# Weight units of the fourth expert in the residual's buffer, conversions and loads of an expert layer reordered

## The edit

The fourth expert's units go to room 2 (the residual's buffer) instead of room 0, the fifth's to room 0, and the seventh's and eighth's change places. ScalarE converts the high parts of 13 units ahead of the blocks and VectorE the low parts of 12. SyncE loads the fourth expert and one unit of the fifth after the residual's store has landed, ahead of the store of the gathered rows; the remaining loads wait until the first two gathers have landed. Unit 3's low part is written earlier, unit 4's after the routing. The clearing of the gather buffers `xs` moves from VectorE to GpSimd. TensorE reads the next block's expert registers, and waits for its units, ahead of `down` of the block before.

```diff
 UNITS = 3 * NE
-UNIT_ROOM = [0, 0, 1, 0, 2, 1, 0, 2]
-READY_UNITS = 11
+UNIT_ROOM = [0, 0, 1, 2, 0, 1, 2, 0]
+READY_HIGH, READY_LOW = 13, 12
 
 
 def units_beside(i):
 
-    first = READY_UNITS + 2 * i
+    first = READY_LOW + 2 * i
     return [n for n in (first, first + 1) if n < UNITS]
...
             sp.dma_start(out[:, NT, :], h_last[:, :]).then_inc(base_out, 16)
-            unit_loads_of(3, (0, 1))
+            sp.wait_ge(base_out, 48)
+            sp.wait_ge(x_ready, 2 * B)
+            unit_loads_of(3)
+            unit_loads_of(4, (0,))
             rows = x_rows.rearrange("(b l) w -> l b w", b=B)
             sp.wait_ge(gates_ready, 1)
             sp.wait_ge(xlow_ready, B // 2 + 1)
             for lt in range(2):
                 sp.dma_start(rows[P * lt:P * lt + P], xr[:, B * lt:B * lt + B, :]).then_inc(x_out, 16)
             sp.dma_start(rows[NT], xr[0:B, 2 * B, :]).then_inc(x_out, 16)
-            unit_loads_of(3, (2,))
-            sp.wait_ge(base_out, 48)
             sp.sem_inc(landed, 1)
-            for e in range(4, NE):
+            sp.wait_ge(xs_in[1], 16)
+            unit_loads_of(4, (1, 2))
+            for e in range(5, NE):
                 unit_loads_of(e)
...
             x_low(B // 2)
+            pool.wait_ge(parts_ps, 1)
+            nc.gpsimd.memset(xs, 0.0).then_inc(xs_clear, 1)
...
-            high_parts(9, 10)
+            high_parts(*range(9, READY_HIGH))
...
-                high_parts(*units_beside(i)[0:1])
+                high_parts(*[n for n in units_beside(i)[0:1] if n >= READY_HIGH])
                 act.wait_ge(ht_ps, i + 1)
...
-                high_parts(*units_beside(i)[1:2])
+                high_parts(*[n for n in units_beside(i)[1:2] if n >= READY_HIGH])
...
             n3 = second_stats(3)
+            low_parts(3)
             pair_logits(1)
             mean_times_root(3, n3, norm_ready)
             last_positions()
             pair_logits(2)
-            low_parts(3, 4)
             own.inc(v.memset(lg[:, 2 * B], 0.0))
-            v.memset(xs, 0.0).then_inc(xs_clear, 1)
-
             own.inc(v.tensor_copy(ids16, C["ids"]))
...
-            low_parts(5, 6, 7)
+            low_parts(4, 5)
             turned(0, 0)
             gates(0)
-            low_parts(8, 9, 10)
+            low_parts(6, 7)
             turned(1, 1)
             gates(1)
+            low_parts(*range(8, READY_LOW))
             hidden(0)
...
             turn_rows(1)
             turn_hidden(0, 0)
+            units_of_expert(1)
+            e = expert(1)
             for i in range(1, NBLK):
-                units_of_expert(i)
-                e = expert(i)
                 up(i, e, i % 2)
                 if i + 1 < NBLK:
                     turn_rows(i + 1)
+                    units_of_expert(i + 1)
+                    e_next = expert(i + 1)
                 down(i - 1, e_before, (i - 1) % 2, i <= 2)
                 turn_hidden(i, i % 2)
-                e_before = e
+                e_before, e = e, e_next
             down(NBLK - 1, e_before, 1, False)
```

## The computation

```python
h = _L0_tok_ref(x, ...)                                   # (8, 256, 192)
h = concatenate([broadcast(cls_tok), h], axis=1)          # (8, 257, 192)
h = h + _L0_attn_ref(_layernorm(h), ...)                  # convolution by FFT
h = h + _L0_ffn_ref(_layernorm(h), w_fc, w_proj, w_gate)

def _L0_ffn_ref(x, w_fc, w_proj, w_gate):                 # H = 768, NE = 8, K = 2
    router_probs = softmax(x @ w_gate)
    top_p, top_i = top_k(router_probs, 2); top_p /= sum(top_p)
    h = gelu(x @ w_fc[expert])                            # 192 -> 768
    o = h @ w_proj[expert]                                # 768 -> 192
    return sum over the two experts of o * top_p
```

## Baseline

| | |
|---|---|
| time, median of 3 runs | 343.23 us (342.81 to 344.28) |
| profiled execution, its own time | 342.25 us |
| span of the profile | 340.4 us |
| TensorE busy | 280.4 us (82%) |
| VectorE busy | 225.9 us (66%) |
| ScalarE busy | 174.5 us (51%) |
| GpSimd busy | 186.7 us (55%) |
| TensorE on the chain that ended last | 57% |
| GpSimd, DMA, VectorE on that chain | 17%, 8%, 8% |
| most that the DMA moved in one slice of 8.5 us | 303 GB/s |

### One profiled run, no edit

The page is one execution under the profiler, slowest core; times in us unless marked ns, Lnnn a source line. Parts: engine busy times, 40 slices in busy tenths (PEclk is TensorE's granted clock), DMA queues, the critical chain, the costliest instruction groups (busy, mean ns, idle before and its releaser), DMA issues.

```text
span 340.4 us, 7286 instructions
## 1 busy us (share of the span) xinstructions
PE 280.4 (82%) x2432; PEld 214.9 (63%) x2432; DVE 225.9 (66%) x531; ACT 174.5 (51%) x270; POOL 186.7 (55%) x151
## 2 busy tenths in 40 slices
PE   0528739889999999439698999999999999999960
PEld 0418437777455656238376777788888788888740
DVE  4999997346799986799898854555454455444430
ACT  5969992155450467930487844444444444444420
POOL 3788887771201224502547666665766667666331
PEclk9975775999999999955999999999999999999995
DMA  4995550650605140842998223232332323232200
GB/s 124 295 278 203 191 194 10 203 191 1 162 1 164 22 140 2 274 147 66 303 297 230 38 29 59 32 50 43 44 55 35 54 44 43 45 45 28 23 2 0
DMA packets 22816, 35.45 MB, mean 104 GB/s; under 512 B 5350, under 2 KB 16092, under 8 KB 22782
## 3 DMA queue, kind: packets, MB, share of 16 engines
q1 hardware_dynamic: 13406, 26.77, 25.5%
q0 software_dynamic: 9088, 7.65, 14.6%
q10 hardware_dynamic: 288, 0.57, 0.6%
HBM read 29.39 MB, written 7.16 MB: 107 GB/s over the span
## 4 chain that ended last, share of the span: by engine, by line
PE 57%; POOL 17%; DMA 8%; DVE 8%; issue 6%; ACT 1%; POOLq 0%; SPq 0%; DVEq 0%
PE ps L1590 16%; POOL sroom L592 12%; PE ps L1605 10%; PE ps L1613 7%; PE ps L1507 6%; PE ps L1600 5%; PE ps L1466 5%; DMA sroom<-x_rows,idx 4%; POOL sroom L588 4%; DMA out<-sroom,idx 2%; PE ps L1582 2%; DMA id_sb<-id 1%; DVE wroom L1079 1%; PE ps L1571 1%; PE ps L1409 1%
## 5 line engine op out<-in xcount | busy, mean ns | idle before, releaser
L632 POOL DMA_INDIRECT out<-sroom,idx x40 | 64.3, 1607 | 51.8 <-DVE sroom L1289 33.5
L1590 PE MATMUL ps<-wroom,sroom 128*128 x400 | 71.6, 326 | 3.3 <-issue 2.7
L1296 DVE SCALAR_TENSOR_TENSOR sroom<-ps,wsc,sroom 128x768 f16<-128x768 f32 x40 | 40.7, 1017 | 37.5 <-ACT sroom L877 37.5
L623 POOL DMA_INDIRECT sroom<-x_rows,idx x40 | 46.4, 1161 | 29.8 <-DVE idx L1264 17.9
L877 ACT ACTIVATE sroom<-ps,wsc 128x768 f16<-128x768 f32 x40 | 36.0, 901 | 51.0 <-PE ps L1613 51.0
L873 ACT ACTIVATE sroom<-ps,wsc 128x768 f32<-128x768 f32 x40 | 36.1, 902 | 42.6 <-PE ps L1590 42.5
L1590 PEld LDWEIGHTS ps<-wroom,sroom 128*128 128x128 f16 x400 | 38.1, 98 | 26.5 <-issue 5.1
L592 POOL DMA_INDIRECT sroom<-px,id_sb x32 | 42.1, 1317 | 9.8 <-issue 9.8
L1605 PE MATMUL ps<-wroom,sroom 128*128 x480 | 46.5, 247 | 0.2 <-DVE sroom L1296 0.2
L1605 PEld LDWEIGHTS ps<-wroom,sroom 128*128 128x128 f16 x480 | 37.5, 98 | 3.2 <-issue 0.5
L1289 DVE TENSOR_SCALAR sroom<-ps,gate 128x192 f32<-128x192 f32 x40 | 16.7, 417 | 31.6 <-PE ps L1605 30.1
(11 more groups left out here) (271 smaller groups left out, 470.0 us busy)
## 6 DMA issues: line engine op xcount, KB each, us to landing
stage<-w_fc SPq DMA_DIRECT2D x5, 512.0 KB, 7.6
stage<-w_proj SPq DMA_DIRECT2D x5, 512.0 KB, 4.2
stage<-w_proj SPq DMA_DIRECT2D x4, 576.0 KB, 5.6
uroom<-w_fc SPq DMA_DIRECT2D x4, 512.0 KB, 8.7
uroom<-w_proj SPq DMA_DIRECT2D x4, 512.0 KB, 4.2
x_rows<-sroom SPq DMA_DIRECT2D x2, 800.0 KB
sroom<-w_fc SPq DMA_DIRECT2D x4, 384.0 KB, 4.9
sroom<-w_fc SPq DMA_DIRECT2D x8, 192.0 KB, 4.9
```

The costliest lines, as they stand in the source:

```text
L623: nc.gpsimd.indirect_dma_start(xs[:, r, :], None, x_rows, bass.IndirectOffsetOnAxis(ap=idx[:, i:i + 1].bitcast(U32), axis=0), bounds_check ...
L632: nc.gpsimd.indirect_dma_start(out_rows, bass.IndirectOffsetOnAxis(ap=idx[:, i:i + 1].bitcast(U32), axis=0), o_sb[:, i % O_RING, :], None, ...
L1296: v.scalar_tensor_tensor(out=hl[:, par].rearrange("p (k n) -> p k n", k=2), in0=ps[:, 2:4, 0:H // 2], scalar=h_scale, in1=hh[:, par].rearr ...
L1590: ins = mm(ps[:, half, 0:H // 2], lhsT=x3[:, par, x * P:(x + 1) * P], rhs=fc16[:, bass.ds(e * H + (w * N_FC + half * (H // 2)), H // 2)], ...
```

## On the chip

About level: a run takes 0.47% more time than it did.

| | before | after |
|---|---|---|
| time, median (20 runs each) | 342.95 us | 344.56 us |
| lowest to highest | 341.62 to 344.65 | 342.94 to 346.05 |
| ratio, 95% interval | | 1.0047 (1.0033 to 1.0062) |
| profiled execution, its own time | 342.25 us | 344.31 us |
| its span | 340.4 us | 342.5 us |

A forecast was written before the change was run, and what follows sets the result against it. It took VectorE as the limit, in the serial routing chain while TensorE mostly waits and, nearly full, in the first blocks. Routing 1.8, gather 0.7, issue 1.0, conversions 0.5, less 1.0, gave 3.0 us: 340.2 us, range 338.0 to 342.4.

The forecast's parts named there:

- The reads: TensorE's early blocks: 0.34 us of issue before the product is register reads and goes; half counted for six blocks, 1.0 us.
- The routing: VectorE between last logits and gather indices: taking conversions and the clear away frees about 1.8 of 3.7 us.
- unit 3's new place: Unit 3's conversion on VectorE, moved to where VectorE waits for earlier logits: counted as free.
- The held loads and the second gather: First blocks: gather in about 3 us instead of 6.36, block 1 about 1 us sooner, mostly returned; 0.7 us net.
- 1.0 us for unit 4: Unit 4's conversion, moved behind the routing, costs 1.0 us back.
- Conversions ending half a block sooner: VectorE beside the early blocks, nearly full with two conversions a block: 0.5 us gained.
- The way to slower that was named: Row store queues behind 1.7 MB of loads; landing 4 us after indices gives about 344.5 us; slower overall: chance 0.07.

## Review

### Why the prediction was wrong

The slowdown comes from three parts of the change together, and the main one, by what it costs on its own, is the new place of TensorE's register reads: in the kernel before, moving the reads alone took the time from 343.14 to 345.56 us (ratio 1.0065, interval 1.0041 to 1.0090), no less than the whole change costs (1.0047). The other two are the new place of unit 3's conversion and the conversions added ahead of block 0's low hidden part (the low float16 part of its hidden rows, which VectorE writes). With all three put back (of the added conversions one, the twelfth), the changed kernel took 341.64 us against 343.14 (0.9969, interval 0.9945 to 0.9994). Most of the loss lies in the first eight blocks: block 8's first product starts 38.28 us after block 0's, before 36.37.

- **The reads, forecast as 1.0 us gained: the step that failed, with the wrong sign.** The prediction saw 0.3 to 0.4 us of issue ahead of the first products of early blocks, took it for the register reads, and had it vanish once they were placed earlier. It did vanish there, while the second products beside them grew from 0.66 to between 0.85 and 1.00 us. But the new place is behind the turning of the next block's rows, which waits for a gather. At block 5 the chain that ended last runs through this gather in every kernel of this study: it takes 7.3 to 8.1 us beside the experts' loads (302 GB/s from 182 to 184 us in the kernel before, where it lands at 183.81). In the old order the second product of block 3 runs as soon as the rows have come; in the new one the reads come first, and TensorE is idle for 1.34 to 1.51 us, in which the profile shows no other wait. The distance from block 4's first product to block 5's went from 5.08 to 6.66 us in the changed kernel, the largest single loss, and back to 5.24 us with the reads put back alone. In some executions more follows: after the longer idle time the granted clock fell from 1.00 to 0.50 (2.4 to 1.2 GHz) for about 3 us, and with the reads alone moved that distance became 8.16 us. In the changed kernel's own profile the clock held at 1.00; how often it falls wasn't counted.
- **The routing, forecast as 1.8 us: 0.36 arrived.** That the logits would wait for VectorE less was right, but the prediction counted unit 3's new place as free, and so took the logits' own time as fixed. That place delays the short operations on the last positions by 0.25 us; the norm of eight rows then started 0.06 us behind a GpSimd subtraction and took 1.82 us instead of 0.37, and the last logits came 1.4 us later, counted from the last inverse product. With unit 3's conversion moved back, the norm took 0.37 us and the first routing operation came 1.9 us sooner than in the kernel before: the size of the term was right, for a change that leaves unit 3 where it was.
- **The held loads and the second gather, forecast as 0.7 us net: the mechanism was right, the net was not.** The gather came in 2.8 us instead of 6.4 and block 1's first product 0.6 us sooner after block 0's. But VectorE then had two more conversions ahead of block 0's low hidden part (units 4 and 11: 1.0 and 1.4 us), less the time it had been idle: that part started 7.06 us after block 0's first product instead of 5.50, and with it block 0's output, its scatter and, behind the scatter on GpSimd, the gather for block 5, which went out 1.5 us later. The prediction had the return as "most of" 1 us and 1.0 us for unit 4, though its sum kept 0.7 of that 1 us, and did not follow the delay into the gather.
- **Conversions ending half a block sooner, forecast as 0.5 us.** From block 5 to block 8 it is 12.46 us instead of 12.81, so at most 0.35 us arrived; no run takes it apart from the reads.
- **The way to slower that was named, the rows' store behind 1.7 MB of loads, was not the cause.** Its figure, about 344.5 us (340.2 and 4 are 344.2), met the measured 344.56 by luck: in the changed kernel the first gather still waited for the indices. The wait for the store came only where the routing was quick. With unit 3's conversion moved back it cost 0.95 us (block 0's first product 6.23 us behind the indices instead of 5.28); with all three parts put back, hardly anything (5.34 us).

Even with the three put back the kernel gains 0.3%, not the 0.9% forecast: the 1.8 us of the routing arrive at block 0, and the first eight blocks take 36.98 us, 0.6 us longer than before, where the other terms of the sum made them 1.2 us shorter.

What stays open: the shares of the three. Each put back alone moved the time by little more than noise or less (unit 3's place to 1.0018, one conversion fewer to 1.0031, the reads to 1.0037 of the time before, against 1.0047), so the split is read from the traces of single executions. In the changed kernel the reads' part may not be the largest: with the reads put back alone block 8 came only 0.6 us sooner after block 0, since TensorE then waited 1.22 us for block 0's low hidden part, and from there the other two parts gave the larger step, to 0.9969. These two were not put back together without the reads. With the loads no longer held until the second gather has landed, the kernel took 1.0016 of the time before (0.9994 to 1.0038), which settles nothing on the hold.

### What to carry to other kernels

On an engine that takes its instructions in order, moving register reads earlier moves them behind whatever waits there: keep them behind running work, not behind a wait that really blocks, and look for that wait in the block where a transfer comes last, not in the average. When an operation is placed in an idle gap of one engine, follow the operations behind it into the timeline of the engines that they share work with; a shift of 0.25 us decided here over 1.4 us. And a stage where an engine is nearly full returns what an early start gives, unless work is taken out of it.

### What the runs showed of the hardware

A norm of 8 by 192 float32 on VectorE took 0.37 us alone and 1.82 us when GpSimd had begun a subtraction 0.06 us earlier; it ended 0.11 us after GpSimd's next subtraction, so it seems to have stood still for both. The Trainium skill, "SBUF — State Buffer", section "Who interferes with whom", states that VectorE, in a mode that uses both of its ports (one that operations of this kind, `tensor_scalar`, can enter), and GpSimd contend for a shared pair of ports, and that whichever issues first keeps it for its whole instruction while the other "fully blocks". The trace agrees with such a block, and shows besides that the wait spanned two GpSimd instructions, back to back; no run shows in which mode the norm ran.

TensorE's reads of two registers for a block, with a wait for weight units between them, show as 0.2 to 0.6 us of issue at their old place, and as 1.34 to 1.51 us behind the wait for block 5's gather. And this stall (1.76, 2.28 and 2.09 us without work, in two pieces with 0.34 us of work between, after work at a granted clock of 1.00) was followed by the 1.2 GHz level in three of the profiled executions (granted clock 0.50 in a stretch of 2 us), and not in two others (2.04 and 2.44 us), where the clock held at 1.00.
